# Four changes of order in a twelve-stage decoder kernel: attention slots, the context's load, and the norms' spare products

**Trace summary.** The page is one execution under the profiler, slowest core; times in us unless marked ns, Lnnn a source line. Parts: engine busy times, 40 slices in busy tenths (PEclk is TensorE's granted clock), DMA queues, the critical chain, the costliest instruction groups (busy, mean ns, idle before and its releaser), DMA issues. The chain is left out here.

```text
span 3008.3 us, 73991 instructions
## 1 busy us (share of the span) xinstructions
PE 2572.3 (86%) x25429; PEld 2086.9 (69%) x25429; DVE 1720.4 (57%) x4320; ACT 1275.1 (42%) x3972; POOL 1010.9 (34%) x1278
## 2 busy tenths in 40 slices
PE   5998896488999999999655799989986997996796
PEld 3776784276777777777655777777875876776685
DVE  2555586855666666666565556655344984554334
ACT  2443344454444444443324355542542653432353
POOL 2000443333232323222234334435542542011744
PEclk8999997599999999999788999989996998997898
DMA  2000000002000000000200000012420000001332
GB/s 51 2 0 1 13 0 8 4 29 81 0 0 0 0 0 0 0 0 0 59 1 5 22 1 1 1 48 83 117 70 20 1 1 4 1 0 43 119 102 83
DMA packets 108176, 73.21 MB, mean 24 GB/s; under 512 B 19087, under 2 KB 101232, under 8 KB 107731
## 3 DMA queue, kind: packets, MB, share of 16 engines
q1 hardware_dynamic: 99795, 53.96, 6.5%
q0 software_dynamic: 8192, 16.79, 1.8%
HBM read 42.15 MB, written 28.57 MB: 24 GB/s over the span
## 5 line engine op out<-in xcount | busy, mean ns | idle before, releaser
L1511 POOL TENSOR_TENSOR l_xattn_probs<-l_xattn_probs,l_xattn_rsum 128x820 f32<-128x820 f32 x128 | 198.7, 1552 | 509.5 <-DVE l_xattn_rsum L1718 509.5
L1673 ACT ACTIVATE l_xattn_probs<-l_xattn_scores,l_xattn_neg_max 128x205 f32<-128x205 f32 x512 | 214.2, 430 | 169.6 <-DVE l_xattn_neg_max L1711 169.6
L1726 DVE COPY l_xattn_probs_t<-l_xattn_pt 103x512 f32<-103x512 f32 x256 | 175.4, 685 | 64.5 <-PE l_xattn_pt L1597 64.5
L2703 DVE TENSOR_TENSOR l_ffn_hidden<-l_ffn_silu,l_ffn_up 128x256 f32<-128x256 f32 x184 | 77.5, 421 | 185.8 <-ACT l_ffn_silu L2531 176.1
L1597 PE MATMUL l_xattn_pt<-ident,l_xattn_probs 128*103 128x128 f32 x1024 | 167.1, 286 | 4.5 <-DVE l_xattn_probs_t L1726 2.9
L1597 PEld LDWEIGHTS l_xattn_pt<-ident,l_xattn_probs 128*103 128x103 f32 x1024 | 127.2, 169 | 43.6 <-issue 43.4
L2531 ACT ACTIVATE l_ffn_silu<-l_ffn_gate 128x256 f32<-128x256 f32 x184 | 70.5, 383 | 196.9 <-PE l_ffn_up L2442 196.8
L2343 POOL DMA_INDIRECT mix_in<-l_ffn_tokens,l_ffn_row_of x128 | 123.2, 963 | 86.0 <-DVE l_ffn_row_of L2610 48.8
L1711 DVE TENSOR_REDUCE l_xattn_neg_max<-l_xattn_scores 128x4 f32<-128x820 f32 x128 | 129.2, 1009 | 38.7 <-PE l_xattn_scores L1583 38.4
L1614 PEld LDWEIGHTS l_xattn_o<-l_xattn_probs_t,l_xattn_v 103*64 103x64 f32 x2048 | 109.2, 136 | 60.3 <-issue 55.8
L1614 PE MATMUL l_xattn_o<-l_xattn_probs_t,l_xattn_v 103*64 103x128 f32 x2048 | 140.1, 279 | 0.7 <-DVE l_xattn_heads_out_t L1734 0.7
(11 more groups left out here) (738 smaller groups left out, 7212.6 us busy)
## 6 DMA issues: line engine op xcount, KB each, us to landing
mix_out<-l_ffn_sorted SPq DMA_DIRECT2D x20, 512.0 KB, 3.2
l_ffn_sorted<-mix_in SPq DMA_DIRECT2D x12, 512.0 KB, 5.7
mix_in<-zeros SPq DMA_DIRECT2D x10, 512.0 KB, 4.8
l_ffn_sorted<-mix_in SPq DMA_DIRECT2D x8, 448.0 KB, 6.4
mix_in<-l_ffn_tokens,l_ffn_row_of POOLq DMA_INDIRECT x128, 2.2
l_ffn_sorted<-mix_in SPq DMA_DIRECT2D x8, 256.0 KB, 2.9
mix_out<-l_ffn_sorted SPq DMA_DIRECT2D x8, 192.0 KB, 2.1
out<-x_tokens SPq DMA_DIRECT2D x2, 640.0 KB, 4.3
```

What stands on the lines that cost most here:

```text
L1511: nc.gpsimd.tensor_tensor(P[:, u, :, 0:NK], P[:, u, :, 0:NK], rsum[:, u, :].unsqueeze(2).to_broadcast([128, 4, NK]), ALU.mult) \
L1673: last = nc.scalar.activation(P[:, u, hh, 0:NK], S_ps[:, u % 2, eo, jj * NK:(jj + 1) * NK], ACT.Exp, bias=nmax[:, u % 2, eo, jj:jj + 1], a ...
L1726: nc.vector.tensor_copy(PT[:, u % 2, pair, :], PT_ps[0:KH, :]).then_inc(turned_copied.sem, 1)
```

**Starting point.**

| what | value |
|---|---|
| time, median of three runs | 3007.36 us (3004.16 to 3008.44) |
| time of the profiled execution | 3010.11 us |
| its span | 3008.3 us |
| mean granted TensorE clock | 0.918 |
| PE (TensorE matmul) busy | 2572.3 us, 86% |
| PEld (TensorE weight load) busy | 2086.9 us, 69% |
| DVE (VectorE) busy | 1720.4 us, 57% |
| ACT (ScalarE) busy | 1275.1 us, 42% |
| POOL (GpSimd) busy | 1010.9 us, 34% |
| PE busy from 760 to 1440 us (within the L1 cross-attention) | 670.96 of 680 us, granted clock 1.00 |
| PE busy from 60 to 290 us (within the L0 attention) | 212.98 of 230 us, granted clock 0.98 |
| granted clock from 18 to 39 us (the first norm) | 1.00 |
| granted clock from 39 to 50 and from 50 to 60 us (what follows it) | 0.68 and 0.50 |

**Task.**

```python
x = x + _L0_attn_ref(_layernorm(x), ...)        # 16 heads of 8; L3_xattn_ref has the same shape with 77 keys
...
def _L1_xattn_ref(x, latents, ...):             # x is the context, latents the normed tokens
    HEADS, DIM_HEAD = 16, 64
    xn, latn = _layernorm(x, ln1_w, ln1_b), _layernorm(latents, ln2_w, ln2_b)
    q = latn @ Wq
    k, v = jnp.split(jnp.concatenate([xn, latn], axis=1) @ Wkv, 2, axis=-1)
    ...
    weight = jax.nn.softmax(jnp.einsum('bhld,bhnd->bhln', q * scale, k * scale), axis=-1)
    out = jnp.einsum('bhln,bhnd->bhld', weight, v)
    return out.transpose(0, 2, 1, 3).reshape(b, l, INNER) @ Wo
```

**Patch.** Four edits. In `normalize`, TensorE no longer makes identity products: not the twelve at the start, nor the four between groups, nor the eight at the end. In `narrow_heads`, VectorE divides the weighted values of sequence t at the end of slot t, instead of in slot t + 1 between the two maxima. In `l1_cross_attention`, TensorE's slot goes: first transposes, scores, weighted values, one projection, second transposes, the other projections; VectorE takes the maxima ahead of the copies of V, and copies the weighted values of three slots ago behind the maxima, where it had copied those of four slots ago at the slot's beginning. The context and four small vectors are loaded during the first norm, behind its weights, and no longer before the first barrier.

```diff
@@ normalize, TensorE
-                keep_clock(nc, c, spare, 12 if stages else 0)
...
                         if i >= 3 and logits is not None:
                             logits.rows(i - 3)
-                        elif i:
-                            keep_clock(nc, c, spare, 4)
...
-                keep_clock(nc, c, spare, 8)
@@ narrow_heads, VectorE
                 def slot(t, i, g):
                     if has(t, 2):
                         maxima(t + 2, i % 2, 0)
-                    if has(t, -1):
-                        divide(t - 1, 1 - i % 2)
-                    if has(t, 2):
                         maxima(t + 2, i % 2, 1)
                         top_copy(t + 2, i % 2)
                     if has(t, -1):
                         add(t - 1)
                     if i % 2 == 1 and has(t, 1):
                         v_copy(g + 1, 1 - i // 2, t)
+                    divide(t, i % 2)
...
                 def after():
-                    divide(B - 1, 1)
                     add(B - 1)
@@ l1_cross_attention, TensorE
                     if live(two):
                         turn(two[0], two[2], 0)
+                    if has(t, 0):
+                        scores(t, s, u)
+                    if live(three):
+                        weigh(*three)
                     for i in mine[:1]:
                         project(t + 1, 1 - s, i)
-                    if has(t, 0):
-                        scores(t, s, u)
                     if live(two):
                         turn(two[0], two[2], 1)
-                    for i in mine[1:2]:
-                        project(t + 1, 1 - s, i)
-                    if live(three):
-                        weigh(*three)
-                    for i in mine[2:]:
+                    for i in mine[1:]:
                         project(t + 1, 1 - s, i)
@@ l1_cross_attention, VectorE
-                    one, two, four = (earlier(t, s, u, lag) for lag in (1, 2, 4))
-                    if live(four):
-                        o_copy(*four)
+                    one, two, three = (earlier(t, s, u, lag) for lag in (1, 2, 3))
                     if live(two):
                         copy_turned(two[0], two[2], 0)
                     if live(one):
                         invert(one[0], one[2])
+                    if has(t, 0):
+                        maxima(t, u)
+                    if live(three):
+                        o_copy(*three)
                     for i in mine[:1]:
                         v_copy(t + 1, 1 - s, i)
-                    if has(t, 0):
-                        maxima(t, u)
                     if live(two):
                         copy_turned(two[0], two[2], 1)
@@ program
         def inputs(sp):
             sp.dma_start(c["x"][:, :, :], T["x"].rearrange("b s d -> s b d")).then_inc(x_in, 16)
+
+        def l0_norm(loads):
+            def dma(sp):
+                loads["dma"](sp)
+                context(sp)
+            normalize(nc, c, "n0a", c["x"], 128, c["nT"], ["ln"], loads=dict(loads, dma=dma))
+
+        def context(sp):
             sp.dma_start(c["ctx"][:, :, :], T["ctx_1024"].rearrange("b s d -> s b d")).then_inc(context_in, 16)
             for i, n in enumerate(names):
                 sp.dma_start(c["norm_wb"][:, i:i + 1], column(T[n]), allow_slow_non_contiguous=True) \
```

More of the change, by code:

```diff
@@ L4347, in program @@
         stages = [
-            lambda: l0_attention(nc, c, T, normed("n0a")),
+            lambda: l0_attention(nc, c, T, l0_norm),
             lambda: l0_cross_attention(nc, c, T, l0_cross_norms),
```

**After the run.** Change in run time: -0.57%.

The changed kernel takes 2989.7 us (median of six runs, 2984.23 to 2996.95) against 3007.68 us before (median of six, 3004.16 to 3009.61). The ratio is 0.9943, with a 95% interval from 0.9926 to 0.996: 12 to 22 us less. The forecast was 2985 us, in a range from 2964 to 3006.

What follows compares the result with a forecast made beforehand. The largest touched stage, the L1 cross-attention, was taken as set by TensorE's order (busy 671 of 680 us). L1 14, narrow-head stages 4 and start 4.5, with norms 0, made about 22 us off: 2985 us, range 2964 to 3006.

Steps and rivals of the forecast that it cites:

- the 14 us forecast for the L1 cross-attention: L1 cross-attention: 20 us saved on TensorE's passages over 128 slots, 6 given back through VectorE, 14 us kept.
- the two other gains: Narrow-head stages, net 4 us from the later division; kernel start, norm beginning 4 to 5 us sooner, counted as 4.5.
- the norms' nothing: Norms without identity products: about 13 lose a tail, lower clock takes it back; counted 0, uncertain by 8 us.
- The start: Start of the kernel: barrier follows SyncE's last small issue at 15.4 us; x alone lets the norm begin 4 to 5 us sooner.
- The division: L0 attention and L3 cross-attention: 0.31 us wait a step goes, every second step returns about 0.5 us; net 4 us.
- The passages on TensorE: L1 cross-attention: three passages between array shapes remain of four, one worth some 0.16 us, 20 us over 128 slots.
- What VectorE gives back: L1 cross-attention: queued VectorE work holds the next slot's transposes by 0.1 to 0.2 us in some slots, 6 us back.
- The norms: Norms: last eight identity products end about a microsecond after the last copy; lower clock offsets their removal, 0 us in sum.

**Why the prediction was right, and where a term was off.**

The forecast, 22 us less, was of the right direction and size; 18 us (12 to 22) were measured. The main causes of the measured outcome are the context's late load with the late division, 12.1 us with these two alone in the old kernel, and the new order of the L1 cross-attention, 4.7 us alone. The changed norms alone gave 2.9 us back, within their uncertainty. The three add up to 13.9 us, inside the interval. That the total came so near is in part luck: of the 14 us forecast for the L1 cross-attention 4.7 came, of the 8.5 for the two other gains 12.1, and the norms' nothing was made of two large parts that cancel.

**The start: right.** It was said that the first barrier waits for SyncE's last small issue and not for the tokens, and that 4 to 5 us lie there. The tokens had landed at 11.5 us and that issue began at 15.4. With the context's issue moved, the first statistics started at 13.1 instead of 18.1 us.

**The division: right in mechanism, and near in size.** The forecast was that the weighted values no longer wait 0.3 us a step, that every second step gives 0.5 us back through late maxima, and that 4 us are left for both stages. Less was given back: the wait for late maxima was 0.55 and 0.18 us by turns in every second step of the L0 attention, and 0.48 us in every fourth of the L3 cross-attention. The mean steps fell by 0.07 and 0.13 us, about 2 and 4 us over 31 steps each, 6 together.

**The passages on TensorE: right.** One passage less in each L1 slot, three instead of four, was priced at 0.16 us, an estimate from the pauses of 0.17 to 0.25 us and the load-ahead of 0.1 us (0.11 us from a projection's load behind transposes to its product, in both traces). In the changed kernel three of the four slots of a sequence are 0.18 to 0.19 us shorter than before. With one projection put between scores and weighted values again every slot was 0.17 to 0.18 us longer, and the kernel 15.9 us. Per sequence 0.70 us were to be had, 22 us in the stage.

**What VectorE gives back: the mis-sized term.** The forecast gave 0.1 to 0.2 us in some slots, 6 us in all, to the next transposes' wait for the second turned copy, and so left 14 us. The stage kept 5: a sequence went from 22.43 to 22.27 us. In one slot of four the transposes came 1.44 us behind the last projection's loads, where 0.82 us is the free distance; this 0.62 us, and not 0.2, eats most of the 0.70. Two things make it. One is VectorE's order: copy of heads, V's copy (0.68 us), then the turned copy. With the turned copy put ahead of V's, the distance fell by 0.18 us, to 1.26. The other 0.44 us is TensorE's own new order: its second transposes stand only one projection ahead of the next slot's first ones, which write the same bank, and transposes, their copy of 0.69 us and the next transposes follow one another with no more than 0.2 us between them. The same run shows what V's copy had stood first for: the output projection of the sequence's last slot, which waits for it, came 1.03 us later, and the kernel took 3014.49 us. The forecast had named the wait for the second turned copy, and sized it at a third of what it costs: 6 us where some 17 of 22 were lost. It had put it down to VectorE's queue, which the run shows for less than a third of it.

**The norms: right as a sum, for a reason that was half seen.** It was counted that the last eight products' microsecond comes back and that lower clocks eat it, 0 in all, uncertain by 8 us. With all identity products gone from the kernel before, and nothing else changed, it took 3009.85 us against 3006.99. With only the last eight of each norm gone it took 2987.97 us. So the tail is worth 19 us (14 to 25) and not the 13 that "a microsecond in 13 norms" makes: there are fifteen such tails, and four of them ran at a granted clock of 0.50 to 0.52 and took 3.7 us. And the products ahead and between were worth some 22 us, as the difference of the two runs. Without them the recorded granted clock is 0.50 to 0.53 throughout every norm but the first, where it was 0.72 to 0.93, most norms' last copies come 0.7 us later (13 us summed over all), and stages that had begun at a granted clock of 1.00 begin at 0.50: the L1 attention's first sixteen passes took 3.75 us against 2.02. The change threw out the part that paid along with the part that cost. The changed kernel with only the tails left out of its norms was not run.

What stays open: the three parts add up to 4 us less than the whole, which the uncertainties hold. Six runs of the changed kernel spread over 13 us, and six of the kernel before over 5.5, but twenty later ones over 9.3, so that shows little. The first stage alone took 285.1 or 288.0 us in kernels that are the same up to there, so differences of 3 us in one stretch of one trace prove nothing.

**What to carry to other kernels.**

Identity products that keep the clock up (0.72 to 0.93 in the later norms with them, 0.50 to 0.53 without) are two things, and they are to be tried apart. Those ahead of and between real products stood in time in which TensorE waited anyway, and they kept the norms and the stages behind them fast, for some 22 us. Those behind the last real product held back the barrier by what stuck out past the last copy: 1.0 us of 1.95 at a granted clock of 1.00, and 3.0 to 3.6 of 3.7 us at 0.50 to 0.52. Where an order of one engine is changed to save passages of 0.17 us, lay out both engines, with the wait that each copy releases. If two uses of one bank move together, the copy between them has to fit into what is left: that cost 0.44 us a sequence here, and a copy of 0.7 us in front of the awaited one 0.2 us at one place and 1.0 at another, as much as six passages. And a DMA issue ahead of a barrier held the barrier back here though nobody behind it needed the data yet: the context and four small vectors took 14 us to issue, and 5.0 us of that came off the start, down to where the tokens' own landing at 10.9 us sets it.

**What the runs showed of the hardware that was not expected.**

The granted clock of the program's first 65 us can't be taken as read: the changed kernel's profile shows 1.00 from the start, but its clock record has its first entry at 65.6 us, and eight passes of transposes in the first norm took 2.27 us, exactly what they took at a recorded 0.50 in a later norm. In the kernel before the first entry is at 22.4 us, and the first norm's transposes (0.60 to 0.66 us for four) agree with the 1.00 shown. The windows of the changed kernel's start and of its norm ahead of the L1 attention, columns as above:

```profile
13.10:35.80 22.70, 8.92 (x32) 5.72 (x32) 13.07 (x79) 13.27 (x30) 14.44 (x26) 1.00 0.43 77
...
590.20:599.20 9.00, 5.65 (x21) 3.58 (x20) 4.39 (x27) 6.50 (x16) 4.33 (x7) 0.50 0.00 0
```

So in this trace, ahead of the record's first entry, the duration of a known instruction tells the clock and the shown value does not. The mean granted clock of the changed kernel (0.884) takes in those 65 us as 1.00.
